# A delta-rule attention stage on one Trainium2 core: token transposes at the front of a slot, the output's low parts and sums a slot later, u copied earlier, the 32x32 inverse cut in ten pieces at two places of a slot

### Which function is being tuned?

```
attn = -(k_beta @ k.T) * tri_strict            # 32x32, strictly lower
for i in 1..31: attn[i, :] += attn[i, :] @ attn   # the inverse of a unit lower triangle
attn = attn + I
u, w = attn @ v, attn @ k_beta
for each chunk:                                # the state S runs from chunk to chunk
    u_new = u_i - w_i @ S
    o_i   = q_i @ S + (q_i @ k_i.T * mask_causal) @ u_new
    S     = S + k_i.T @ u_new
o = rmsnorm(mix * o + (1 - mix) * v) * norm_w @ Wo.T
```

### What does the change do?

Nothing is computed otherwise. Calls move within a slot or to a neighbouring one:

- `tokens_high` (ACT) and `turn_tokens` (PE) come to the front of slot -3 of a group (on PE behind `outputs` and `earlier`), `tokens_low` (DVE) to the front of slot -3 from the front of slot -2, and `normed` (ACT) to the end of slot -4.
- `out_low` and `add_out` (DVE) go from the end of a slot to the front of the next, ahead of `taps`; one slot is added at the end.
- `u_out` (ACT) goes from the end of its slot to ahead of `sums_out`, the second `g_out`, `diagonal`, `out_squares` and `out_high`.
- The block products of slots 14 to 17 are cut in parts. Behind `taps` now stand `pairs_left`, `left_of(b, 1)`, `corner_top`, `corner_of(b, 1)` (slots 14, 15, 16, 17), and at the old place `pairs_right` with `left_of(b, 0)`, `left_end`, `corner_of(b, 0)`, and `turned`.

```diff
--- before.py
+++ after.py
@@ -678,7 +678,7 @@
     NB = NG // 2
     ORDER = (2, 3, 0, 1, 4, 5)
     SPAN, HALF, LAG, RING = 12, 6, 18, 3
-    FIRST, LAST = -6, SPAN * (NB - 1) + LAG + 16
+    FIRST, LAST = -6, SPAN * (NB - 1) + LAG + 17
 
     def group_at(s, rel):
 
@@ -1011,6 +1011,9 @@
             act.wait_ge(S["table"], 1)
 
             for s in range(FIRST, LAST):
+                m = group_at(s, -3)
+                if m is not None:
+                    tokens_high(m)
                 for i in range(2):
                     m = group_at(s, 4 + i)
                     if m is not None:
@@ -1021,10 +1024,6 @@
                         gate_out(m, p)
                         if p < 4:
                             square(m, p)
-                m = group_at(s, -3)
-                if m is not None:
-                    normed(m)
-                    tokens_high(m)
                 for p in range(NCH):
                     m = group_at(s, p - 1)
                     if m is not None:
@@ -1032,6 +1031,10 @@
                 m = group_at(s, 0)
                 if m is not None:
                     gates(m)
+                for k in range(2 * NC):
+                    b = batch_at(s, LAG + k)
+                    if b is not None:
+                        u_out(2 * b + k // NC, k % NC)
                 m = group_at(s, 4)
                 if m is not None:
                     sums_out(m)
@@ -1042,6 +1045,9 @@
                 m = group_at(s, 6)
                 if m is not None:
                     diagonal(m)
+                m = group_at(s, -4)
+                if m is not None:
+                    normed(m)
                 for gi in range(2):
                     b = batch_at(s, LAG + 5 + 4 * gi)
                     if b is not None:
@@ -1050,10 +1056,6 @@
                         b = batch_at(s, LAG + 8 + 4 * gi + h)
                         if b is not None:
                             out_high(2 * b + gi, h)
-                for k in range(2 * NC):
-                    b = batch_at(s, LAG + k)
-                    if b is not None:
-                        u_out(2 * b + k // NC, k % NC)
 
 
         @block.vector
@@ -1169,32 +1171,37 @@
             def product(out, left, right, count):
                 add_up(out, multiply(left, right, count), count + 1)
 
-            def pairs_of(b):
+            half_b = [slice(16 * e, 16 * e + 8) for e in range(2)]
+            half_e = [slice(16 * e + 8, 16 * e + 16) for e in range(2)]
+            xm8 = [xm[:, 8 * e:8 * e + 8, 0:8] for e in range(2)]
+
+            def pairs_left(b):
 
                 r0 = b * 34 + 14
-                half_b = [slice(16 * e, 16 * e + 8) for e in range(2)]
-                half_e = [slice(16 * e + 8, 16 * e + 16) for e in range(2)]
-                xm8 = [xm[:, 8 * e:8 * e + 8, 0:8] for e in range(2)]
                 pr = [multiply(acm[:, half_e[e], half_b[e]], tcm[:, half_b[e], half_b[e]], r0, 512 * e) for e in range(2)]
                 for e in range(2):
                     add_up(xm8[e], pr[e], r0 + 1 + e)
-                pr = [multiply(tcm[:, half_e[e], half_e[e]], xm8[e], r0 + 3 + e, 512 * e) for e in range(2)]
+
+            def pairs_right(b):
+
+                r0 = b * 34 + 18
+                pr = [multiply(tcm[:, half_e[e], half_e[e]], xm8[e], r0, 512 * e) for e in range(2)]
                 for e in range(2):
-                    add_up(tcm[:, half_e[e], half_b[e]], pr[e], r0 + 5 + e)
-
-            def left_of(b):
-                r1 = b * 34 + 22
-                for e in range(2):
-                    half_i = slice(8 * e, 8 * e + 8)
-                    product(xm[:, half_i, 0:8], acm[:, 16 + 8 * e:24 + 8 * e, 0:16], tcm[:, 0:16, 0:8], r1 + 2 * e)
-                product(xm[:, :, 8:16], acm[:, 16:32, 8:16], tcm[:, 8:16, 8:16], r1 + 4)
-
-            def corner_of(b):
-                r1 = b * 34 + 22
-                product(tcm[:, 16:24, 0:16], tcm[:, 16:24, 16:24], xm[:, 0:8, :], r1 + 6)
-                for e in range(2):
-                    half_k = slice(8 * e, 8 * e + 8)
-                    product(tcm[:, 24:32, half_k], tcm[:, 24:32, 16:32], xm[:, :, half_k], r1 + 8 + 2 * e)
+                    add_up(tcm[:, half_e[e], half_b[e]], pr[e], r0 + 1 + e)
+
+            def left_of(b, e):
+                half_i = slice(8 * e, 8 * e + 8)
+                product(xm[:, half_i, 0:8], acm[:, 16 + 8 * e:24 + 8 * e, 0:16], tcm[:, 0:16, 0:8], b * 34 + 22 + 2 * e)
+
+            def left_end(b):
+                product(xm[:, :, 8:16], acm[:, 16:32, 8:16], tcm[:, 8:16, 8:16], b * 34 + 26)
+
+            def corner_top(b):
+                product(tcm[:, 16:24, 0:16], tcm[:, 16:24, 16:24], xm[:, 0:8, :], b * 34 + 28)
+
+            def corner_of(b, e):
+                half_k = slice(8 * e, 8 * e + 8)
+                product(tcm[:, 24:32, half_k], tcm[:, 24:32, 16:32], xm[:, :, half_k], b * 34 + 30 + 2 * e)
 
             def turned(b):
                 dve.wait_ge(S["ps_r"], b * 34 + 34)
@@ -1266,9 +1273,18 @@
                     b = batch_at(s, LAG + 4 + 4 * gi)
                     if b is not None:
                         mixed(2 * b + gi)
-                m = group_at(s, -2)
+                m = group_at(s, -3)
                 if m is not None:
                     tokens_low(m)
+                for gi in range(2):
+                    for h in range(2):
+                        b = batch_at(s, LAG + 9 + 4 * gi + h)
+                        if b is not None:
+                            out_low(2 * b + gi, h)
+                    for j in range(2):
+                        b = batch_at(s, LAG + 11 + 4 * gi + j)
+                        if b is not None:
+                            add_out(2 * b + gi, j)
                 for i in range(2):
                     m = group_at(s, 4 + i)
                     if m is not None:
@@ -1277,6 +1293,18 @@
                     m = group_at(s, p)
                     if m is not None:
                         taps(m, p)
+                b = batch_at(s, 14)
+                if b is not None:
+                    pairs_left(b)
+                b = batch_at(s, 15)
+                if b is not None:
+                    left_of(b, 1)
+                b = batch_at(s, 16)
+                if b is not None:
+                    corner_top(b)
+                b = batch_at(s, 17)
+                if b is not None:
+                    corner_of(b, 1)
                 for k in range(2 * NC):
                     b = batch_at(s, LAG + k)
                     if b is not None and k % NC:
@@ -1295,15 +1323,6 @@
                 m = group_at(s, 6)
                 if m is not None:
                     v_scaled(m)
-                for gi in range(2):
-                    for h in range(2):
-                        b = batch_at(s, LAG + 8 + 4 * gi + h)
-                        if b is not None:
-                            out_low(2 * b + gi, h)
-                    for j in range(2):
-                        b = batch_at(s, LAG + 10 + 4 * gi + j)
-                        if b is not None:
-                            add_out(2 * b + gi, j)
                 b = batch_at(s, 12)
                 if b is not None:
                     system(b)
@@ -1312,13 +1331,14 @@
                     rows_of(b)
                 b = batch_at(s, 14)
                 if b is not None:
-                    pairs_of(b)
+                    pairs_right(b)
+                    left_of(b, 0)
                 b = batch_at(s, 15)
                 if b is not None:
-                    left_of(b)
+                    left_end(b)
                 b = batch_at(s, 16)
                 if b is not None:
-                    corner_of(b)
+                    corner_of(b, 0)
                 b = batch_at(s, 17)
                 if b is not None:
                     turned(b)
@@ -1485,6 +1505,9 @@
                     b = batch_at(s, LAG + k)
                     if b is not None and k % NC:
                         earlier(2 * b + k // NC, k % NC)
+                m = group_at(s, -3)
+                if m is not None:
+                    turn_tokens(m)
                 for i in range(2):
                     m = group_at(s, 4 + i)
                     if m is not None:
@@ -1493,9 +1516,6 @@
                     m = group_at(s, p - 1)
                     if m is not None:
                         projection(m, p)
-                m = group_at(s, -3)
-                if m is not None:
-                    turn_tokens(m)
                 for p in range(4):
                     m = group_at(s, p + 1)
                     if m is not None:
```

### Where does the old version spend its time?

How to read it: one execution, slowest core, us unless ns; L and a number is a source line. 1 busy time by engine, 2 the same in 40 slices (tenths; PEclk the granted TensorE clock), 3 DMA queues, 4 the chain that set the end, 5 groups by cost and what they waited for, 6 DMA issues and landing times. The chain is left out here.

```text
span 2041.0 us, 34008 instructions
## 1 busy us (share of the span) xinstructions
PE 1616.4 (79%) x11108; PEld 1446.2 (71%) x11108; DVE 1272.7 (62%) x2850; ACT 864.0 (42%) x1508; POOL 562.1 (28%) x635
## 2 busy tenths in 40 slices
PE   2699999999999999999956678657748647556991
PEld 1598898898889888889845457546637546545990
DVE  4466666666766667666456786685665664564775
ACT  2355556555655555554534333322323202433550
POOL 5422212222322221221122112121202101574551
PEclk9799999999999999999977658668858658557995
DMA  5200001000010000000000000000000000535548
GB/s 132 73 1 0 0 11 42 0 0 0 11 42 0 0 0 1 1 0 0 1 22 1 1 1 1 0 1 1 1 0 2 1 0 1 170 119 139 158 145 270
DMA packets 54934, 68.97 MB, mean 34 GB/s; under 512 B 10240, under 2 KB 47872, under 8 KB 54816
## 3 DMA queue, kind: packets, MB, share of 16 engines
q1 hardware_dynamic: 45216, 43.25, 7.1%
q0 software_dynamic: 8448, 23.15, 3.7%
q10 hardware_dynamic: 1152, 1.06, 0.2%
HBM read 42.05 MB, written 25.38 MB: 33 GB/s over the span
## 5 line engine op out<-in xcount | busy, mean ns | idle before, releaser
L599 PEld LDWEIGHTS ACC<-w_w,g_w 128*128 128x128 f32 x3072 | 388.8, 188 | 44.7 <-DVE g_w L457 19.4
L599 PE MATMUL ACC<-w_w,g_w 128*128 128x256 f32 x3072 | 404.9, 282 | 14.7 <-DVE g_w L457 14.3
L585 PE MATMUL MID<-h,w_w 128*128 128x512 f32 x1536 | 404.5, 398 | 11.0 <-DVE h L386 11.0
L311 ACT ACTIVATE g_w<-MID,col 128x512 fp32r<-128x512 f32 x256 | 176.2, 688 | 386.4 <-PE MID L585 379.2
L457 DVE TENSOR_TENSOR g_w<-gfull,g_w 128x512 fp32r<-128x512 f32 x256 | 179.7, 702 | 239.2 <-ACT gfull L312 239.0
L585 PEld LDWEIGHTS MID<-h,w_w 128*128 128x128 f32 x1536 | 270.5, 188 | 59.5 <-DVE h L386 12.0
L192 POOL TENSOR_SCALAR veps<-mv 128x4 f32<-128x4 f32 x64 | 23.2, 362 | 662.8 <-DVE mv L374 662.8
L312 ACT ACTIVATE gfull<-MID,col 128x512 f32<-128x512 f32 x256 | 174.3, 681 | 0.0
L206 POOL TENSOR_TENSOR x<-x,b_bc (+2 forms) x128 | 132.4, 1063 | 55.1 <-DVE hn L380 55.1
L386 DVE TENSOR_TENSOR h<-full,h 128x512 fp32r<-128x512 f32 x128 | 101.4, 792 | 54.8 <-ACT full L262 51.9
L1360 PE MATMUL bk<-a_w,qkv_w 128*128 128x512 f32 x288 | 104.8, 514 | 22.1 <-DVE cv L1101 17.8
(11 more groups left out here) (241 smaller groups left out, 2952.5 us busy)
## 6 DMA issues: line engine op xcount, KB each, us to landing
xs<-slots SPq DMA_DIRECT2D x80, 129.0 KB, 2.3
st_w<-w SPq DMA_DIRECT2D x8, 1024.0 KB, 7.1
ys<-slot_out SPq DMA_DIRECT2D x16, 512.0 KB, 6.8
gu_w<-wgu SPq DMA_DIRECT2D x16, 256.0 KB, 4.5
out<-x SPq DMA_DIRECT2D x8, 512.0 KB, 7.5
dn_w<-wd SPq DMA_DIRECT2D x16, 128.0 KB, 5.2
slot_out<-y,dest_i POOLq DMA_INDIRECT x80, 2.6
slots<-pad SPq DMA_DIRECT2D x9, 129.0 KB, 4.5
```

The costliest lines, as they stand in the source:

```text
L311: act.activation(g_w[:, m, HI, :], MID[m][:], ACT.Gelu, bias=column(l, 8 + f)).then_inc(gelu_done, 1)
L585: last = pe.matmul(MID[m][:], w1_w[:, a, h, fs], h2[par][:, b, h, :], start=(i == 0), stop=(i == 5))
L599: last = pe.matmul(o, g_w[:, m, a, tok], w2_w[:, b, f, :], start=(f == 0 and i == 0 and t % 2 == 0), stop=(f == NF - 1 and i == 2), skip_g ...
```

### What were the times without the change?

| | |
|---|---|
| median of 3 runs | 2045.22 us (2042.83 to 2052.55) |
| the profiled execution | 2042.76 us, its span 2041.0 us |
| attention, first taps to end | 1063.69 to 1740.20 us of the span |
| busy, whole span | PE 1616.4 (79%), DVE 1272.7 (62%), ACT 864.0 (42%), POOL 562.1 (28%) us |

### What happened to the run time?

The edit saved 4.5% of the run time.

The changed kernel took 1957.8 us (median of 4, 1949.9 to 1960.6) against 2048.9 for the kernel before on the same chip: ratio 0.955 (95% interval 0.951 to 0.959). Its profiled execution took 1957.7 us, the span is 1956.0, 85 us shorter than before's. The attention, from first taps to end, went from 676.5 to 593.6 us, and began 2.3 us earlier.

What follows compares the result with a forecast made beforehand. No engine was full: waits between PE, DVE and ACT and the call order bound the attention. Terms -32.5 - 10.5 - 13 - 6 = -62 took the profiled 2042.8 to 1980.8; 2.4 for the median gave 1983 us, range 1956 to 2020.

Steps and rivals of the forecast that it cites:

- the tail: Behind slot 53: `sum_squares` no longer behind a waiting `add_out`, -5; with -1 for the first group, -6.
- Inverse stretches: Slots 26 to 29, 38 to 41, 14 to 17: nearly DVE's busy time plus 3.4 us of handovers, -32.5.
- DVE never waits: Bound of the term for slots 26 to 29, 38 to 41, 14 to 17: -42 us.
- Slots 32 and 33: Slot 32 some 3 us longer, 13.6; slot 33 15.5 instead of 25.6, with `solved` starting earlier; net -7.
- it can't get much shorter: Slot 33, forecast at 15.5 us: its PE work is 16.36 us at clock 0.75, less at a higher one.
- they cancel: Slots 20, 21, 2, 3, 8, 9: 3 us more at the front against the earlier `solved`; taken as nothing.
- The rival of a front that holds up taps: Turning slots: late `normed` holds up DVE's queue with taps; 11 us delay gives about 2058 us; chance 0.06.
- u's share: u copied first: somewhat under two thirds of the 20.8 us that `residual` waits behind `earlier`, -13.
- The waits that the sum started from: In the attention: DVE waits 45.6 us for `out_high` (13 times) and 34.9 us for `out_product` (11 times).
- 2021: Rival: the waits only change place; half the inverse part (-16) kept, u gives 6, the rest nothing; chance 0.18.
- The clock rival: PE waits in smaller pieces and runs faster: some 4 us in each of three periods, 12 more, 1971; chance 0.12.
- The contention with POOL: Block products meeting POOL's multiplication for `vm` would lose some 1.4 us each; taken as 0, at most +7.

Runs made afterwards that it cites:

- x_low: The changed kernel with `tokens_low` behind the taps of its slot instead of ahead of them: 1938.1 us, ratio 0.946.
- b_u: The kernel before with only u copied first: 2023.5 us, ratio 0.990.
- a_u: The changed kernel with u copied last again, behind `out_high`: 1968.2 us, ratio 0.964.
- b_out: The kernel before with only `out_low` and `add_out` moved to the front of the next slot: 2002.8 us, ratio 0.980.
- a_out: The changed kernel with `out_low` and `add_out` put back at their old places: 1969.3 us, ratio 0.962.
- a_whole: The changed kernel with the inverse's pieces all at the slot's end, in the same slots as before: 1965.5 us, ratio 0.961.

### Why was the prediction right, and where its sizes were off?

The direction, the main place and the range were right (1957.8 in 1956 to 2020, at its edge). The forecast was 1983 and the sum -62; up to the end of the attention the profiled executions gave -85.2. That the range held is partly luck: one term was far too small. By terms:

| term | forecast | measured |
|---|---|---|
| slots 14-17, 26-29, 38-41 | -32.5 | -40.8 |
| slots 30-33 | -10.5 | -14.2 |
| other turning slots (0-13, 18-21) | 0 | +2.4 |
| u (slots 22-25, 34-37, 42-45) and the tail, and the start | -13 - 6 | -8.4 - 21.8 - 2.3 |

*Inverse stretches: right in mechanism, handovers mis-sized.* I gave 3.4 us of handovers in four slots; DVE idled 0.6, 0.6 and 1.1. The bound "DVE never waits", -42, was the better value, since no slot of these stretches needs something that comes late. That `tokens_low` would wait for nothing there, `out_low` neither, is in the rows.

*Slots 32 and 33: nearly right.* 13.2 and 13.9 us, against 13.6 and 15.5 forecast. `solved` starts 3.1 us after taps, as worked out. But slot 33 did not lie at its PE work, as "it can't get much shorter" supposed: 16.36 us in 108 matmuls at clock 0.75 became 10.95 in 91 at 0.88, in a slot of 13.88. Fewer matmuls fell into it (slot 32 has 103 instead of 78), and `solved` took 2.44 us instead of 3.62. Slots 30 and 31 gave 5.0 instead of 3.5.

*The front of the other turning slots: nearly right, and the one place where the change loses.* Slots 2, 8, 20 and 32 got 5.2, 5.2, 4.8 and 2.6 us longer, the slots behind them 6.7, 4.4, 3.5 and 11.7 shorter. So "they cancel" missed by 0.7 us in the first three pairs, with slot 21 at the lower clock. Most of the 2.4 in the table is slot 0 (+1.9), whose length lies between 4.2 and 7.7 us in these kernels whether or not the tokens' calls moved. The rival of a front that holds up taps is a real wait (23.1 us), and x_low, with one call behind taps, was 16 us shorter, 7.6 of them in the turning slots. What decided against that rival is its size: the longest of these waits was 5.9 us, and it would have needed 9 in each of seven slots.

*The failed step is the tail.* "Behind slot 53 only solving and the output chain are left ... -5", together with u's share, covered under 10 us; slots 46 to 53 and the last stretch together gave -21.8. From b_u and a_u, u is 6 of the last stretch's 10.5 us and from b_out and a_out the output calls 3.4 to 4.1: the two add up. I had costed u from `residual`'s wait alone and set `out_high`'s place ahead of it at nothing there, though in the tail no taps hide it: u's chain is PE, ACT, PE. In slots 46 to 53 all four parts contribute (2.4 to 6.9 alone), 11.3 together. More than half of these 11.3 is a stretch that the sum left out: DVE works on four inverses, and the inverse term names three. From the first `mixed` behind slot 49's rows to the transpose in `turned` of slot 53, before (with its longest wait) and after:

```profile
1620.39:1660.47 40.08, 8.91 (x38) 7.54 (x37) 35.05 (x30) 2.43 (x3) 5.92 (x4) 0.50 0.00 0
```

```profile
1655.80 2.91 DVE L1243 TENSOR_TENSOR om<-om,ors 128x1024 f32<-128x1024 f32 x1 [3.31 <-POOL ors L860]
```

```profile
1551.67:1585.80 34.13, 6.95 (x28) 5.99 (x28) 33.79 (x30) 1.74 (x2) 4.97 (x3) 0.52 0.00 0
```

DVE idled 5.0 us there and 0.3 after. Its longest wait, 3.3 us for POOL's `ors`, now has a block product in front of it. The stretch is 6.0 us shorter, and the sum put it at nothing without a reason.

*The waits that the sum started from.* "45.6" and "34.9" leave out the attention's last waits; up to its end they were 49.1 and 41.0 us, and what was missing lay in the tail that was put too low. Two rivals' times (2021 and 2058) also lack the 2.4 us that the forecast adds for the median.

*The clock rival* was there in small: granted clock 0.73 to 0.79, PE's work in the period 113.8 to 109.6 us; 4 us, not 12. It went the other way in single slots: the granted clock of slots 21 and 37 fell from 0.87 to 0.64 and from 0.85 to 0.56, and `outputs` took 7.09 us there instead of 3.8 and 4.2. The Trainium skill's "TensorE: Matmul & The Clock Gate", section "Part 1: The HAM clock gate", says that activity releases a throttled array, and the trace agrees in direction for slots 26 to 29, which went from 0.64 to 0.75 with PE's idle time cut from 32.1 to 16.4 us; it does not for slots 21 and 37.

*The contention with POOL* cost DVE next to nothing: `scaled` met `vm` in 5 of 8 groups before (not "two or three") and after. A block product of 1024 elements took 1.88 to 2.04 us beside POOL's powers, and the 24 of that size took 1.87 to 2.00 us in the kernel before.

### What carries over to other kernels?

In a slotted schedule of in-order engines, add up one engine's work per slot: where the slot is longer, some producer and consumer stand in the same slot. Put the consumer a slot later, behind work that needs nothing. Several ways to fill the same idle time are not additive, the busiest engine's work is the floor, so measure each with the others in place. A call that waits belongs behind the one that heads the slot's chain, unless its input is sure to be there: moving `tokens_low` by one call took its slot 32 from 13.2 to 8.8 us. And before a difference of a few us between two kernels is put down to a call, look at PE's granted clock in that slot: the same calls took 11.6 us in one slot and 14.4 in another of the same execution.

### What did the runs show that was not expected?

POOL's power of 32 elements took 5.44 us in the kernel before, in all eight groups. In the changed kernel the one of slot 29 took 6.98 us (and 7.00 in slot 41). It stands beside DVE's block product:

```profile
1330.78 2.02 DVE L1163 TENSOR_TENSOR prod<-tcm,gd 128x1024 f32<-128x1024 f32 x1
...
1331.14 6.98 POOL L820 TENSOR_TENSOR rs<-sse,half 128x32 f32<-128x32 f32 x1
```

The product is not enough to explain it. In the kernel before two such products ran beside the power of slot 16, and nothing got longer:

```profile
1192.55 5.44 POOL L820 TENSOR_TENSOR rs<-sse,half 128x32 f32<-128x32 f32 x1
1193.06 1.87 DVE L1161 TENSOR_TENSOR prod<-tcm,gd 128x1024 f32<-128x1024 f32 x1
...
1196.22 1.93 DVE L1161 TENSOR_TENSOR prod<-tcm,gd 128x1024 f32<-128x1024 f32 x1
```

In a_out, where `out_low` and `add_out` stand elsewhere, the powers of slots 29 and 41 took 5.44 us again, in b_out and a_whole 6.21. What lengthens it is open; nobody waited for it. The Trainium skill, "GPSIMD Engine Reference", section "1. Specifications", says that its SBUF interfaces are shared with VectorE for instructions with two SBUF inputs. The block products are such; the rows of slot 29 fit that rule, those of slot 16 do not.
